# Graph layers and a mixture of experts: the gather of the next routed tile moved to the head of the tile, row indices kept on chip, the adds made into the output

**Profiler page.** One profiled execution on the slowest core, in us unless ns is written; L12 is line 12 of the kernel. 1 busy time (PEld: TensorE's weight loads), 2 busy tenths in 40 slices (PEclk: granted clock), 3 DMA queues, 4 the chain that ended last, 5 costly groups with the idle time before them and its releaser, 6 DMA issues. The chain is left out here.

```text
span 2236.4 us, 35616 instructions
## 1 busy us (share of the span) xinstructions
PE 1821.4 (81%) x8050; PEld 1320.0 (59%) x8051; DVE 1350.6 (60%) x1791; ACT 834.2 (37%) x1837; POOL 885.6 (40%) x887
## 2 busy tenths in 40 slices
PE   0469959999757598999965399999999988998895
PEld 0335547777546456777753276666676665666663
DVE  7976748888769334555543774556335657446542
ACT  0551047777544213333311232335223534324331
POOL 3790016656501103665641245334343333443431
PEclk9999979999978699999987689999999999999998
DMA  9400031111171302222112431476615588646654
GB/s 290 119 1 3 1 79 41 41 44 40 31 179 46 120 0 48 39 38 42 34 23 63 144 113 18 150 246 196 221 29 173 188 302 303 212 149 235 219 167 140
DMA packets 101911, 253.13 MB, mean 113 GB/s; under 512 B 33203, under 2 KB 33961, under 8 KB 101076
## 3 DMA queue, kind: packets, MB, share of 16 engines
q1 hardware_dynamic: 60994, 202.40, 27.4%
q10 hardware_dynamic: 18720, 28.09, 5.4%
q0 software_dynamic: 22144, 21.97, 5.2%
HBM read 221.55 MB, written 32.75 MB: 114 GB/s over the span
## 5 line engine op out<-in xcount | busy, mean ns | idle before, releaser
L1501 PE MATMUL psum<-w,work 128*128 128x384 f32 x1344 | 453.7, 496 | 0.0
L771 POOL DMA_INDIRECT logit_tab<-logit,idx x352 | 339.3, 964 | 260.0 <-issue 124.1
L1501 PEld LDWEIGHTS psum<-w,work 128*128 128x128 f32 x1344 | 259.5, 195 | 173.0 <-issue 11.0
L806 PE MATMUL psum<-fs_hi,pick 125*128 x704 | 250.9, 356 | 68.3 <-ACT pick L852 35.7
L1179 DVE TENSOR_TENSOR w_lo<-w_in_rows,w_hi 128x1536 fp32r<-128x1536 f32 x96 | 181.2, 1939 | 173.8 <-ACT w_hi L1176 163.7
L1363 POOL PARTITION_BROADCAST all_rows<-row x112 | 212.4, 1896 | 114.0 <-DMA row<-in_L_ffn_ln_b 62.1
L806 PE MATMUL psum<-fd_hi,pick 125*128 x704 | 256.1, 364 | 0.1
L904 DVE SCALAR_TENSOR_TENSOR relu<-psum,attn_s 128x768 f32<-128x768 f32 x176 | 161.7, 955 | 143.4 <-PE psum L806 127.0
L806 PE MATMUL psum<-fd_lo,pick 125*128 x704 | 239.8, 341 | 0.0
L806 PE MATMUL psum<-fs_lo,pick 125*128 x704 | 239.8, 341 | 0.0
L806 PEld LDWEIGHTS psum<-fs_hi,pick 125*128 125x128 f32 x704 | 133.7, 190 | 123.2 <-issue 105.3
(11 more groups left out here) (318 smaller groups left out, 2944.2 us busy)
## 6 DMA issues: line engine op xcount, KB each, us to landing
w_in_rows<-in_L_ffn_fc_w SPq DMA_DIRECT2D x96, 768.0 KB, 6.5
w<-in_L_ffn_fc_w SPq DMA_DIRECT2D x96, 768.0 KB, 6.1
rows<-row_tab ACTq DMA_DIRECT2D x92, 256.0 KB
logit_tab<-absent SPq DMA_DIRECT2D x5, 2187.5 KB
pair<-logit_tab SPq DMA_DIRECT2D x5, 2187.5 KB
logit_tab<-logit,idx POOLq DMA_INDIRECT x352
weights<-in_L_gnn_W1s SPq DMA_DIRECT2D x1, 2304.0 KB
weights<-in_L_gnn_W1d SPq DMA_DIRECT2D x1, 2304.0 KB
```

The costliest lines, as they stand in the source:

```text
L771: nc.gpsimd.indirect_dma_start(logit_tab[k], bass.IndirectOffsetOnAxis(ap=idx[:, u:u + 1], axis=0), logit[:, u, :], None).then_inc(scatter ...
L806: last = nc.tensor.matmul(psum[0:EB, to + lo:to + hi], pick[:, i, v, side * EB:(side + 1) * EB], parts[side][half][:, bass.ds(tiles[2 * (i ...
L1501: last = nc.tensor.matmul(bank[3 + b][:, 0:HALF], hT[:, c, :], w2[:, c, b * HALF:(b + 1) * HALF], start=(c == 0), stop=(c == KF - 1))
```

**Timings so far.**

| | us |
|---|---|
| time, median of 3 runs (2220.02 to 2222.54) | 2220.52 |
| the profiled execution's own time | 2237.94 |
| its span | 2236.4 |
| TensorE busy | 1821.4 (81%) |
| VectorE busy | 1350.6 (60%) |
| GpSimd busy | 885.6 (40%) |
| ScalarE busy | 834.2 (37%) |
| mean granted TensorE clock | 0.929 of full |

**Computes.**

```
x = x + gnn(layernorm(x), src, dst, ...)
xf = layernorm(x)
scores = xf @ gate_w + gate_b;  scores[:, :1] = -1e9
probs = softmax(scores);  topv, topi = top_k(probs, 3)
combine[t, topi[t]] += topv[t];  combine[:, :1] += 1.0
h = gelu(xf @ fc1_w[e] + fc1_b[e])
h = (h - mean) * rsqrt(var + 1e-5) * ln_w[e] + ln_b[e]
y[e] = h @ fc2_w[e] + fc2_b[e]
out = x + sum_e combine[:, e] * y[e]
```

**Patch.** Four things are done. (1) The slot indices of all routed tiles are loaded once, as a column for each tile, into `tokens` in on-chip memory; GpSimd copies one column into `slot_idx` where it loaded 1 KB from device memory. (2) In a routed tile the gather for the next tile is the first thing that GpSimd does; for the first routed tile it stays where it was. (3) The residual rows are written to the output itself, after the issue of the shared expert's first three weight pieces instead of ahead of them, and the spare rows aren't written; the indirect adds go to the output, with indices above 624 skipped. (4) The last stage, the copy from `total_rows` to the output, is gone.

```diff
-        slot_idx = fb("slot_idx", [S, 2], I32)
+        slot_idx = fb("slot_idx", [S, 1], I32)
+        tokens = fb("tokens", [S, NTAB - SHARED, 1], I32)
...
-        row_is_shared = fb("row_is_shared", [NTAB, S])
+        row_is_shared = y[0:NTAB, 4 * S:5 * S]
...
-                for lo, hi in APART:
-                    sp.dma_start(total_rows[0:N, :].rearrange("(t p) d -> p t d", p=P)[lo:hi],
-                                 x_rows[lo:hi]).then_inc(total_out, 16)
-                sp.dma_start(total_rows[N:N + S, :].rearrange("(p r) d -> p r d", r=2),
-                             x_rows[0:S // 2, 0:2, :]).then_inc(total_out, 16)
                 for c in EARLY:
                     sp.dma_start(w1_in_rows[:, c, :], fc1_w[0, c * 128:(c + 1) * 128, :]).then_inc(w1_in[c], 16)
+                for lo, hi in APART:
+                    sp.dma_start(out.rearrange("(t p) d -> p t d", p=P)[lo:hi], x_rows[lo:hi]).then_inc(total_out, 16)
...
                 sp.wait_ge(merged_out, 16)
+                with nc.allow_non_contiguous_dma(reason="a column per tile"):
+                    sp.dma_start(tokens[:], slot_token[SHARED * S:, :].rearrange("(j s) o -> s j o", s=S)[:, :, 0:1]
+                                 ).then_inc(tokens_in, 16)
                 sp.wait_ge(choice_set, 16 * TOP)
                 sp.wait_ge(shared_out, 16)
-                sp.wait_ge(total_out, 48)
+                sp.wait_ge(total_out, 32)
...
                 def gather(j, again):
                     if again:
                         pool.wait_ge(x_turned, j - SHARED)
-                    nc.gpsimd.sem_inc(go, 1)
-                    nc.gpsimd.dma_start(slot_idx[:], slot_token[bass.ds(j * S, S), :]).then_inc(idx_in, 16)
-                    pool.wait_ge(idx_in, 16 * (j - SHARED + 1))
+                    nc.gpsimd.tensor_copy(slot_idx[:], tokens[:, bass.ds(j - SHARED, 1), :]
+                                          .rearrange("s o i -> s (o i)")).then_inc(idx_ok, 1)
+                    pool.wait_ge(idx_ok, j - SHARED + 1)
                     nc.gpsimd.sem_inc(go, 1)
                     nc.gpsimd.indirect_dma_start(xg[:], None, token_rows,
                                                  bass.IndirectOffsetOnAxis(ap=slot_idx[:, 0:1], axis=0)).then_inc(xg_in, 16)
...
-                    nc.gpsimd.indirect_dma_start(total_rows, bass.IndirectOffsetOnAxis(ap=out_idx[:, 0:1], axis=0),
-                                                 y[:], None, compute_op=ALU.add).then_inc(y_out, 16)
+                    nc.gpsimd.indirect_dma_start(out, bass.IndirectOffsetOnAxis(ap=out_idx[:, 0:1], axis=0),
+                                                 y[:], None, bounds_check=N - 1, oob_is_err=False,
+                                                 compute_op=ALU.add).then_inc(y_out, 16)
...
                 def tile(j, before, again, add=True):
+                    if not isinstance(j, int):
+                        gather(j + 1, True)
                     spread_row(j, 0, again)
                     if add:
                         add_rows(j - 2)
...
                     if isinstance(j, int) and j + 1 == SHARED:
                         pool.wait_ge(tables_ok, 1)
-                        pool.wait_ge(merged_out, 16)
+                        pool.wait_ge(tokens_in, 16)
                         pool.wait_ge(token_out, 48)
                     load_row(j + 1, 0, j + 1, True)
-                    if not isinstance(j, int) or j + 1 >= SHARED:
-                        gather(j + 1, not isinstance(j, int))
+                    if isinstance(j, int) and j + 1 == SHARED:
+                        gather(j + 1, False)
                     spread_row(j, 3, again)
                     load_row(j + 1, 1, j + 1, True)
...
-    with stage(nc) as (last_stage, sem):
-        written = sem("written")
-        with nc.Block() as block:
-            @block.sync
-            def _(sp):
-                sp.dma_start(out.rearrange("n d -> (n d)").rearrange("(p e) -> p e", p=128),
-                             total_rows[0:N, :].rearrange("n d -> (n d)").rearrange("(p e) -> p e", p=128)).then_inc(written, 16)
-                sp.wait_ge(written, 16)
```

More of the change, by code:

```diff
@@ L103, in gnn_moe @@
         ones = sb("ones", [P, 128])
-        total_rows = dram("total_rows", (N + S, D))
         gnn = ExitStack()
@@ L109, in gnn_moe @@
         with moe:
-            mixture(nc, a, out, moe, sb, dram, bank, x_space, x_rows, ident, eps, before, ones, total_rows)
+            mixture(nc, a, out, moe, sb, dram, bank, x_space, x_rows, ident, eps, before, ones)
 def row_stats(nc, chain, src, width, stats, mv):
@@ L1132, in graph_layers, with mixture @@
         kept.close()
-def mixture(nc, a, out, moe, sb, dram, bank, x_space, x_rows, ident, eps, before, ones, total_rows):
+def mixture(nc, a, out, moe, sb, dram, bank, x_space, x_rows, ident, eps, before, ones):
     def mb(name, shape, dt=F32):
@@ L1246, in mixture @@
         row_in = [sem(f"row_in{u}") for u in range(2)]
-        idx_in, xg_in, y_out, go = (sem(s) for s in ("idx_in", "xg_in", "y_out", "e_go"))
+        tokens_in, idx_ok, xg_in, y_out, go = (sem(s) for s in ("tokens_in", "idx_ok", "xg_in", "y_out", "e_go"))
         out_idx_in, y_ok = sem("out_idx_in"), sem("y_ok")
@@ L1640, in _ @@
                 act.wait_ge(xf_ok, T)
-                act.wait_ge(total_out, 48)
+                act.wait_ge(total_out, 32)
                 for n in range(2 * T):
```

**Estimate beforehand.** The prediction took the routed tiles to run one after another through TensorE, with waits for gathered rows and then weight splits as bounds. Sum: 2220.5 - 22 - 8 - 2.5 + 4 = 2192 us, range 2182 to 2205 us.

**Effect.**

| | before | after |
|---|---|---|
| time, median of 5 runs each, us | 2220.52 (2217.52 to 2225.91) | 2231.69 (2230.81 to 2238.35) |
| the profiled execution's own time, us | 2237.94 | 2234.92 |
| its span, us | 2236.4 | 2233.3 |

The account below looks back on a forecast made before the run.

Parts of the forecast that it names:

- the 22 us that were forecast: Routed tiles: the gain left from 30.6 us of waits for gathered rows after 9 us are taken back.
- All 30.6 us of waiting should go: Routed tiles: issuing the gather earlier, without the index fetch, ends TensorE's 9 waits for gathered rows, 30.6 us in total.
- only 9 us would be given back: Routed tiles: 9 us of the ended waits are not gained, as the next expert's weight splits bound most of these tiles.
- 32.8 us as the length of a tile: Routed tiles: one bound by the weight split takes 32.8 us between first products, against TensorE's own work of about 30.
- The copy at the end: End of the span: the copy stage goes, its DMA issued at 2228.05 and the end at 2236.4, gaining 8 us.
- the wait for the last add: End of the span: the wait for the last add, issued at 2216.54, stays.
- The start: Start: first weights no longer queue behind 2.3 MB of output rows, so ScalarE's first copy comes 2.5 us earlier.
- The load of the column: Queue starting the first routed expert's weights: one added token load in 4-byte pieces, only partly hidden, costs 4 us.
- The strongest way to the other side: Column load takes some 40 us, holding back first gather and weights, giving 2228 us; chance of slower 0.03.
- The small copy of indices on GpSimd: GpSimd: the added copy of indices costs nothing that is waited for.

**Why the forecast came out on the wrong side.**

The main cause is a side effect of the new order on GpSimd. That engine works in program order. The gather at the head of a routed tile waits until TensorE has turned the previous tile's rows, and the spreading of the tile's first vector, which used to start 3 to 6 us ahead of VectorE's last three weight splits in most tiles, waits behind it and falls on them. The splits take 6.55 us in all 14 tiles that change expert, where they took 5.09 in 11 of them before; in the other three a broadcast fell on them already (6.54). With only the two calls swapped back, the vector spread first and the gather still early, the kernel took 0.9912 of the time before, where the changed one takes 1.0053. With the gather behind the add the kernel took 0.9933, and 1.0063 when the spreading alone was then held back. And the same wait put into the kernel before, and nothing else, gave 1.0064. That wait holds back the add and the loads behind the broadcast as well, but with the vector spread first they were just as late, and the splits stayed at 5.09 us. Nor was the vector late for its reader: no wait of VectorE in the changed kernel ends with a broadcast. That the broadcast's running beside VectorE costs the time is therefore shown from both sides. The kernel before was not free of such meetings: in 12 of its tiles a broadcast fell on the VectorE instruction ahead of the last splits, which took up to 2.93 us in place of 1.82 (some 10 us in all, and none of it in the changed kernel). But in 9 of these 12 TensorE then had to wait for its gathered rows anyway, so the delay was hidden; on the splits of the changed kernel it isn't.

In size, with the two calls swapped back: the splits of the whole kernel take 177.3 us in place of 198.3, TensorE waits 43.3 us ahead of its first products in place of 64.1, and the routed tiles take 725.1 us in place of 749.4, 24.3 less (one profile each). The clock takes a part in it: behind a gap the first product mostly starts at the lower level, its 36 matmuls take 9.8 to 11.4 us in place of 8.7 to 8.9, and the next splits wait for that product to use up the pieces. But slow starts came without the late broadcast too, once TensorE waited ahead of the first product and no longer for rows: the 36 matmuls of all 23 tiles add up to 204.8 us in the kernel before, 217.5 with the gather at its old place, 222.5 with the calls swapped back and 227.7 in the changed kernel. So the broadcast adds some 5 us to these matmuls, and most of the difference to the kernel before was there without it. How much time the clock alone is worth stays open: a filler that kept TensorE busy through the gap brought the full speed back, but it was too long and that kernel slower.

What the Trainium skill, SBUF — State Buffer, Who interferes with whom, states agrees with this: a VectorE instruction with two inputs in on-chip memory contends with a GpSimd instruction that reads there. The split has two such inputs and the broadcast reads its row there; the trace has 6.55 us with the two together and 5.09 us apart. The same section calls the ports that the two share an exclusive lock. The trace fits that: the broadcast, issued while the second split ran, took 2.39 us in place of 1.79 and ended at 1825.27, and the third split ended 1.47 us after it, though it had started at 1823.53 and takes 1.75 by itself.

The other half of the miss has nothing to do with the broadcast. Without the collision the routed tiles would still not have gained the 22 us that were forecast: with the vector spread first and the gather early they took 725.1 us where the kernel before took 727.6. The 30.6 us of waiting for rows were gone, and the wait ahead of the first product had grown from 14.2 to 43.3 us, so 29.1 us came back there.

Point by point:

- "All 30.6 us of waiting should go": right, no wait for gathered rows is left. But the step behind it, that only 9 us would be given back, is the one that failed. It took 32.8 us as the length of a tile bound by the weight splits, as if the change left the splits and TensorE's clock alone (that tile runs from 1865.84 to 1899.10, 33.3 us: the row at 1866.30 is not the product's start). In the part of the trace compared, the tiles became 36.0 to 36.5 us, and over all routed tiles TensorE's wait ahead of the first product went from 14.2 to 64.1 us. The gain of 22 us became a loss of 21.8 us over the routed tiles, and this miss of 44 us is more than the whole miss of the sum. About 24 us of it are the broadcast on the splits, about 20 the waits that came back ahead of the first product even without it.
- Nor was the gather's place worth what was counted. With the indices on chip and the gather at its old place only 4.9 us of its waits were left, and that kernel was the fastest, at 0.9884; its routed tiles took 716.4 us, 11.2 less than in the kernel before. The index fetch of 4.69 us had carried most of the lateness. The early gather with the vector spread first is 7 us slower than that (2206.91 to 2199.76, one chip). No run was made on this; in the traces the splits of the whole kernel take 177.3 us there and 170.6 with the gather at its old place, as the order of GpSimd's calls also decides how often other broadcasts fall on the first three splits of a tile.
- The copy at the end, counted as 8 us: from the issue of the last add to the end of the span it was 19.9 us and is 7.6, so 12.3. The 8 us of the copy are gone as counted; the wait for the last add, which was said to stay, went from 11.5 us to 7.6 at most.
- The start, counted as 2.5 us: ScalarE's first copy comes 14.5 us after the mixture's start in place of 20.6, and from the mixture's start to the first product of the first routed tile it is 178.0 us in place of 180.7. That profile is the odd one: in the five other kernels with the new start the same stretch took 172.0 to 174.4 us, so 6 us and more are gained there, more than twice what was counted.
- The load of the column, charged with 4 us: it landed 3.9 us after its issue, and GpSimd was not seen to wait for it. The stretch that holds it became shorter all the same. The strongest way to the other side was looked for here, in the wrong place.
- "The small copy of indices on GpSimd costs nothing that is waited for": right as far as it goes, with the copy and the gather's issue beside them the splits stayed at 5.09 us. The sentence asked what the new instructions cost, and not what they push back.

**What to carry to other kernels.**

When an operation with a wait is put ahead of others on an in-order engine, list what stands behind it and ask for each what it will now run beside; a thing that nobody waits for can still slow the engine that somebody waits for. A gain read from waits that end is bounded by the next chain, and here that chain took nearly all of it back, 29.1 of 30.6 us, even where its own operations were left alone; where the change slows them it becomes a loss. And where a change does two things to the same wait, here the place of the gather and the fetch of its indices, price the cheaper one first: it may leave nothing for the other.

**What the hardware showed that was not expected.**

- A broadcast on GpSimd (one row of 1536 numbers to 128 partitions) lengthened three VectorE splits of 128x1536 from 5.09 to 6.55 us. In the routed tiles of every trace, three splits that no broadcast touched took 5.08 to 5.10 us. An index copy of 128x1 and the issue of an indirect gather in the same place didn't lengthen them; the copy itself took up to 1.70 us there, and 0.18 us at the shortest.
- Another VectorE instruction of 128x1536 with two inputs in on-chip memory, a multiply-add of the normalisation, took 1.82 us by itself and 2.93 beside a broadcast.
- TensorE's granted clock was 0.57 of full over the 4 us behind a gap of 3.59 us in the kernel after. A gap of 2.06 us in the kernel before left it at 1.00. The length of the gap alone doesn't settle it: another gap of 2.06 us in the same kernel, ahead of 1571.65, was followed by 4.4 us at 0.61, and with the gather at its old place products behind gaps of 2.0 to 2.9 us ran slow in 12 of 14 cases (36 matmuls in 9.9 to 10.2 us). The Trainium skill, TensorE: Matmul & The Clock Gate, What's actually happening, has the clock passed in full or by half, 2.4 or 1.2 GHz, according to how busy the engine has been; the two values here fit that, 0.57 as a mean over mostly the lower level.
- 36 multiplies of a 128x128 by a 128x128 matrix in full-width floats stand as 72 records and took 8.20 us.

The stretch behind that second gap of 2.06 us in the kernel before (columns as above, the clock is 0.61):

```profile
1571.60:1576.00 4.40, 4.35 (x12) 3.44 (x13) 1.36 (x3) 0.00 (x0) 2.08 (x3) 0.61 0.91 353
```
